# Edge batches moved between the two stages of a graph layer: two per feature step, the middle ones with split messages

## What was changed

Each feature step now has two batches (52 in all), and the squared sums have 54 (27/28 per step). The four middle steps still have one batch each, but their messages are now split between VectorE and ScalarE. In a feature step the register for the first accumulation is loaded before the sums of the squares (`squares_a`), not behind them.

```diff
-CN, CD = 3, 2
-EN, ED = 67, 56
+CN, CD = 2, 1
+EN, ED = 27, 28
...
-        early = (S_T - S_EDGE) * CN // CD + S_A - S_T
+        whole = (S_T - S_EDGE) * CN // CD
+        early = whole + S_A - S_T
...
-                for k in range(0 if b < early else KA, SB * TE):
+                for k in range(0 if b < whole else KA, SB * TE):
...
-            def accumulate(b, s):
-                t = dve.value_load(ts_row[0:1, b * SB + s:b * SB + s + 1], min_val=0, max_val=NT - 1)
+            def tile_of(b, s):
+                return dve.value_load(ts_row[0:1, b * SB + s:b * SB + s + 1], min_val=0, max_val=NT - 1)
+
+            def accumulate(b, s, t=None):
+                if t is None:
+                    t = tile_of(b, s)
...
-            def edge_batches(batches):
+            def edge_batches(batches, t=None):
...
-                        accumulate(b - 2, 0)
+                        accumulate(b - 2, 0, t)
...
-                    if b < early:
+                    if b < whole:
                         ins.then_inc(s_msg, 1)
                     if b >= 2:
                         accumulate(b - 2, 1)
-                    if b >= early:
+                    if b >= whole:
...
+                first = edges(step)[0:1]
+                tile = tile_of(first[0] - 2, 0) if first and first[0] >= 2 else None
                 if 0 <= t - 1 < NT:
                     summed = squares_a(t - 1)
                     squares_b(t - 1, summed)
-                edge_batches(edges(step)[0:1])
+                edge_batches(first, tile)
```

## What the kernel has to compute

```python
xn = _layernorm(x)
# 1. graph attention: per-edge weights, messages summed per destination
h = (xn @ W).reshape(N, 4, 64)
e = leaky_relu(a_src[src] + a_dst[dst]);  e = exp(e - segment_max(e, dst)[dst])
out = segment_sum((e / segment_sum(e, dst)[dst])[:, :, None] * h[src], dst)
# 2. attention with features of second order: 8 heads of 32
kn, qn = normalized keys and queries
kv_mod = einsum('bhni,bhnj,bhne->bhije', kn, kn, vN)          # "feature steps"
y = A * einsum('bhni,bhnj,bhije->bhne', qn, qn, kv_mod) + ... # "squared sums"
x = x + graph + mix;  x = x + ffn(_layernorm(x))              # 8 experts, top 2
```

## Baseline

| | |
|---|---|
| time, median of 3 runs (lowest to highest) | 1358.96 us (1357.87 to 1361.54) |
| the profiled execution: its time, its span | 1358.57 us, 1356.8 us |
| busy share of the span: PE, DVE, ACT, POOL | 86%, 61%, 52%, 53% |
| gathers, L881 POOL: number, busy, first and last start | 440, 440.4 us, 224.0 and 826.6 us |
| batch products, L1331 PE: instructions, busy | 880, 227.1 us |
| message scaling, L1022 ACT: instructions, busy | 1224, 304.1 us |
| accumulations, L1937 DVE: number, busy | 220, 93.3 us |
| one-hot matrices, L1947 DVE: number, busy, mean | 110, 75.4 us, 686 ns |

### One profiled run, no edit

One profiled execution on the slowest core, in us unless ns is written; L12 is line 12 of the kernel. 1 busy time (PEld: TensorE's weight loads), 2 busy tenths in 40 slices (PEclk: granted clock), 3 DMA queues, 4 the chain that ended last, 5 costly groups with the idle time before them and its releaser, 6 DMA issues.

```text
span 1356.8 us, 25375 instructions
## 1 busy us (share of the span) xinstructions
PE 1165.4 (86%) x7867; PEld 843.2 (62%) x7868; DVE 833.2 (61%) x1663; ACT 706.6 (52%) x2369; POOL 723.7 (53%) x690
## 2 busy tenths in 40 slices
PE   5979845888888789999999994457999999999996
PEld 4645533545544454545545463457999999999996
DVE  7798887899999855656656666975233323323321
ACT  2700115877877878777777773331333333333332
POOL 5577213777656677777777775702333334333322
PEclk9888965899999889999999998558999999999998
DMA  7554584333222233333433334951122122112211
GB/s 228 195 174 145 190 306 158 102 106 98 84 80 87 82 95 99 119 117 103 116 117 106 112 114 174 391 204 32 32 37 40 29 36 37 32 34 35 33 23 13
DMA packets 69679, 146.32 MB, mean 108 GB/s; under 512 B 15864, under 2 KB 43852, under 8 KB 68428
## 3 DMA queue, kind: packets, MB, share of 16 engines
q0 software_dynamic: 34688, 74.47, 21.4%
q1 hardware_dynamic: 33116, 67.96, 14.1%
q10 hardware_dynamic: 1776, 2.65, 0.6%
HBM read 125.55 MB, written 20.41 MB: 108 GB/s over the span
## 4 chain that ended last, share of the span: by engine, by line
PE 61%; DVE 22%; issue 5%; DMA 4%; POOL 3%; ACT 3%; DVEq 2%; SPq 1%; POOLq 0%; ACTq 0%
PE ps L1626 15%; PE ps L1636 14%; PE ps L1331 8%; DVE arena L1928 5%; PE ps L1530 4%; PE ps L1267 4%; PE ps L1542 3%; POOL arena L881 3%; PE ps L1236 1%; DVE acc L1937 1%; ACT arena L1022 1%; PE ps L1276 1%; DVEq L1932 1%; PE ps L1499 1%; DVE arena L1894 1%
## 5 line engine op out<-in xcount | busy, mean ns | idle before, releaser
L881 POOL DMA_INDIRECT arena<-h_d,tables x440 | 440.4, 1001 | 187.9 <-issue 125.9
L1022 ACT ACTIVATE arena<-arena 128x64 f32<-128x64 f32 x1224 | 304.1, 337 | 9.3 <-DMA arena<-h_d,tables 9.3
L1331 PE MATMUL ps<-arena 128*128 128x264 f32 x880 | 227.1, 403 | 25.7 <-ACT arena L1022 12.6
L928 POOL DMA_INDIRECT out<-acc,tables x56 | 89.7, 1602 | 254.7 <-DVE acc L2327 236.6
L1331 PEld LDWEIGHTS ps<-arena 128*128 128x128 f32 x880 | 164.8, 196 | 86.9 <-issue 57.0
L1626 PE MATMUL ps<-acc 128*128 128x128 f32 x1792 | 211.7, 277 | 0.0
L1626 PEld LDWEIGHTS ps<-acc 128*128 128x128 f32 x1792 | 207.2, 194 | 0.1
L1636 PE MATMUL ps<-arena,acc 128*128 x896 | 202.5, 379 | 0.0
L1198 ACT ACTIVATE acc<-ps,b_s 128x128 f32<-128x128 f32 x448 | 127.7, 368 | 120.7 <-PE ps L1626 120.7
L1636 PEld LDWEIGHTS ps<-arena,acc 128*128 128x128 f32 x896 | 166.3, 191 | 20.0
L2315 DVE COPY acc<-arena 128x1024 f32 x112 | 80.0, 715 | 122.8 <-PE ps L1626 122.2
(11 more groups left out here) (376 smaller groups left out, 1543.8 us busy)
## 6 DMA issues: line engine op xcount, KB each, us to landing
arena<-dl_d SPq DMA_DIRECT2D x20, 640.0 KB, 7.6
arena<-lo_d SPq DMA_DIRECT2D x16, 656.0 KB, 4.0
arena<-h_d,tables POOLq DMA_INDIRECT x440
arena<-in_w SPq DMA_DIRECT2D x4, 1664.0 KB, 11.6
arena<-in_w SPq DMA_DIRECT2D x4, 1632.0 KB, 26.0
arena<-hi_d SPq DMA_DIRECT2D x16, 287.0 KB, 4.6
h_d<-arena SPq DMA_DIRECT2D x25, 128.0 KB, 5.2
xn_d<-acc SPq DMA_DIRECT2D x5, 640.0 KB, 4.4
```

What stands on the lines that cost most here:

```text
L881: pool.indirect_dma_start(gb[u][:, k, 0:D], None, h_d, bass.IndirectOffsetOnAxis(tsrc[:, j:j + 1], 0)).then_inc(s_gg[u], 16)
L928: pool.indirect_dma_start(out, bass.IndirectOffsetOnAxis(pidx[:, j:j + 1], 0), ys[j % 2], None, bounds_check=N - 1, oob_is_err=False, comp ...
L1022: ins = A_.activation(v, v, ACT.Copy, scale=wm[:, m + k, h:h + 1])
L1331: last = MM(ps[:, 6 + s, 0:ACOL], oh[b % OB][:, m, :], gb[u][:, m, :], start=(k == 0), stop=(k == TE - 1))
```

## Timing with the edit

Change in run time: -0.99%.

| | before | changed |
|---|---|---|
| time, median of 5 runs each (lowest to highest) | 1357.87 us (1354.07 to 1361.54) | 1343.36 us (1342.59 to 1346.52) |
| ratio, 95% interval | | 0.9901 [0.9875, 0.9926] |
| the profiled execution's span | 1356.8 us | 1341.6 us |

The account below looks back on a forecast made before the run. The prediction took a VectorE and ScalarE loop to pace the feature steps, ScalarE and gathers to limit two-batch steps, and TensorE to bound the squared sums: +13 - 2 - 27 - 3 = -19 us, giving 1340 us, range 1329 to 1354.

Parts of the forecast that it names:

- -19 us: Whole kernel: the predicted sum of +13 feature steps, -2 middle steps, -27 and -3 squared sums.
- -32 us: Middle steps and squared sums together: predicted -2 for split messages, -27 for 13 batches, -3 for fewer late gathers.
- +13: Feature steps: predicted net growth, at 10.4 us a step and 270 us in place of 257 us.
- -27 for 13 batches: Squared sums: 54 batches in place of 67, each costing TensorE 2.06 us, predicted to save 27 us.
- -3 at the end: End of the squared sums: fewer late gathers, predicted to save 3 us.
- the right limit (eight gathers a step): Feature steps: eight gathers were predicted to fill 10.3 us of a two-batch step, expected at 10.4 us.
- 1.29 us a gather: Feature steps: predicted price of one gather, (440.4 + 125.9) / 440, so eight fill 10.3 us.
- The early load, predicted to hide up to 15 us: Feature steps: loading the register earlier should hide VectorE's 0.64 us standing, up to -15 us over 24 steps.
- +16.5 us for the feature steps: Feature steps: 13 of them become two-batch steps at 1.27 us more each, +16.5 us before the load's gain.
- Middle steps, predicted -2: Middle steps: splitting four batches' messages takes 2 us of ScalarE work from each, mostly hidden, -2 us.
- The rival: Feature steps: poor overlap stretches two-batch steps to 11.6 us, adding 45 us, time 1371 us; chance of slower 0.08.

## Afterwards

### Why the prediction was right

The main cause, shown: 13 of the 110 edge batches left the stage of squared sums, which TensorE bounds, and the stage fell from 333.1 to 299.1 us; the feature steps and the middle steps that took them in grew by only 17.8 and 1.3 us. Sum of the stages: +0.5 + 17.8 + 1.3 - 34.0 - 0.8 = -15.2 us, the difference of the spans (1356.8 and 1341.6 us). The prediction had -19 us, 1340 us and this structure. Its -32 us for the middle steps and squared sums together came out as -32.7 us; what it missed is in the feature steps, +17.8 us in place of +13.

What each part is worth was measured by taking it back alone, each time beside the kernel before:

| kernel | us | ratio to the kernel before |
|---|---|---|
| changed, three times | 1343.4, 1344.8, 1342.2 | 0.9901, 0.9906, 0.9894 |
| register load put back behind the sums of the squares, twice | 1337.8, 1339.0 | 0.9854, 0.9872 |
| old numbers of batches | 1346.6 | 0.9908 |
| ScalarE scales all middle messages again | 1345.6 | 0.9910 |

So the moved batches, with the split that by the last row does nothing that can be measured, suffice for the whole gain, and more. The load doesn't add to it. But the load and the split without the moved batches give 0.9% too: given the load, the move is worth some 3 us, within the noise.

**Squared sums, predicted -27 for 13 batches and -3 at the end; measured -34.0.** The -27 was nearly right: TensorE's busy time fell by 24.6 us there. That TensorE bounds the stage was tested in the kernel before: without a quarter of the gathers there (GpSimd busy 184 us in place of 249) the stage shrank by 5.7 us only, from 333.1 to 327.4. The mis-sized term is the end of the stage: TensorE's idle time fell by 9.4 us, and that test gave 5.7 us, so gathers that ran out of lead cost some 6 to 9 us, not 3. Some of it is the soft border to the middle steps: over both stages TensorE was busy 25.5 us less and idle 7.2 us less, where the prediction had 27 and 5.

**Feature steps, predicted +13; measured +17.8.** The prediction named the right limit (eight gathers a step), and mis-sized it. It took the mean of the whole program, 1.29 us a gather, so 10.4 us a step; in the trace the changed kernel's steps are 9.9 to 11.4 us, 10.68 on average. With a quarter of the gathers left out the steps fell to 9.90 us, the stage from 275.4 to 258.1 us, and the kernel to 1318.4 us. That is where the change's remaining price lies: VectorE and ScalarE could run the two batches in 9.90 us a step, no longer than the mean of 9.93 before. The longer gathers are mostly those that start while VectorE writes a one-hot matrix: in the trace between 230 and 500 us, 38 such gathers last 1.26 us on average in the changed kernel, the others 0.97 us; before there were 8. All that the gathers in this stretch last beyond 0.95 us adds up to 15.0 us, before to 7.2 us: some 8 us that the mean of 1.29 us didn't hold.

**The early load, predicted to hide up to 15 us, of which the limit of 10.4 us a step leaves 3.5.** The step of the reasoning was only half right. Without the load's gain the prediction had +16.5 us for the feature steps, and with the load put back they took 273.5 and 274.4 us, +15.9 and +16.8: that term was right. There VectorE sets a step of 10.54 us, with 0.66 us of standing still in it. The early load does away with this 0.66 us, and VectorE's own work would then allow 9.90 us; but now the gathers set the step, and since 36 to 38 of them start within a one-hot matrix in place of 26 to 28, eight take up to 11.06 us. The stage lasted 275.4 to 279.4 us with the load, so the 3.5 us did not come; the kernel took 1342.2 to 1344.8 us with it and 1337.8 and 1339.0 us without. With the old numbers of batches, where VectorE did set the step, the load paid: together with the split it gave 1346.6 us beside 1359.8, and took 10.5 us from the feature steps. So the two parts gain 0.9% (load and split) and 1.3 to 1.5% (move and split) without each other, and do not add up. What fits this is that both use the same reserve, the 37.2 us in which GpSimd waited for buffers before: 20.3 us of it are left with the load and the split alone, 2.7 and 3.7 us with the move and the split alone, 5.2 to 6.7 us with all. With a quarter of the gathers of the feature steps left out and all of the change kept, the gain is 41 us (1318.4 us beside 1359.8). That the reserve is the reason was not isolated further.

**Middle steps, predicted -2; measured +1.3**, within the 4 us by which their border moves. They are paced by gathers too: ScalarE waits about 3 us for rows in each of the last three of the four batches, and about 1 us when it scales the whole batch, so splitting its work only makes it wait longer. With ScalarE doing all of it again the kernel took 1345.6 us beside 1344.8: no difference.

**The rival, 1371 us by feature steps of 11.6 us.** It wasn't far from single steps (11.06 us), but the mean stayed at 10.68 us. The change would have paid nothing, by an estimate, at 32.7 us over 26 steps above the old mean, 11.2 us a step.

### What to carry to other kernels

When work is moved from one stage to another, look for the engine that serves both: here the gathers ran through all stages, and their idle time before the change (37 us) by this account limited what the receiving stage could take in, not only the idle time of the engine that set its pace (0.64 us a step). Two improvements that draw on one such reserve must be measured together and each alone: here moving the batches without the early load took 1337.8 and 1339.0 us, with it 1342.2 to 1344.8 us, though the load shows up well in the trace. And a mean duration over the whole program is a poor price for an operation whose neighbours the change alters.

### What the hardware showed beyond that

- A gather issued by GpSimd holds it for 0.95 us and 0.30 us more until the next. It is 1.3 to 1.45 us long when it starts while VectorE writes a 128x512 one-hot matrix from two operands in SBUF (1.45 us: 0.05 us after the matrix's start; 1.33 us: 0.18 us after it), and 1.06 us when it starts within the 0.42 us product of two SBUF operands. It looks like a wait and not like a slower rate: in the ten profiles, some 860 gathers that start within a `TENSOR_TENSOR` of two SBUF operands and are stretched to over 1 us end 0.82 to 0.84 us after that instruction, whatever its length; within one of 128x880 a gather takes up to 1.79 us. All gathers over 1 us start within such an instruction; one that has started before it keeps its 0.95 to 0.97 us.
- An operand in PSUM makes the difference: some 1350 gathers of these profiles start within a `TENSOR_TENSOR` with one operand in PSUM, up to 2.15 us long, with more than 0.12 us of it left, and last 0.95 to 0.97 us (in one step of the changed kernel, a gather that starts 0.98 us into an instruction of 2.15 us takes 0.96 us). So the one-hot matrix stretches them by its two SBUF operands, and not because VectorE is busy.
- The Trainium skill, "SBUF — State Buffer", section "Who interferes with whom", says that VectorE and GpSimd share a pair of ports, and that a `tensor_tensor` with both inputs in SBUF takes the read side of it. It also says that such an instruction contends with a GpSimd instruction that reads SBUF, which a gather does for its row numbers (`tables`): the 0.95 us against up to 1.45 us agree. It infers, though, that the writing of descriptors isn't held up by it. These gathers are held up, by 0.3 to 0.5 us within a one-hot matrix; which part of a gather waits, and whether for that port, no run here shows.
- In nine steps of the changed kernel (270 to 370 us), in each of which ScalarE waits for rows, a step equals eight gathers to 0.01 us, and the collisions repeat at the same place in every step. Behind them the rhythm breaks, and steps of 10.2 to 10.3 us follow.
